# fp32 attention product and 64-row score halves in a fused cross-attention and expert block

## What was changed

The exponentials stay in fp32 and are multiplied by the values in fp32: `PH`, `PL`, `VR` and `SM` are gone, and `VB` holds 18 fp32 numbers a head and tile instead of 36 in fp16. The two score products take 64 rows of the array each, one pair of heads (`rp`) on each half and with a bank of its own, instead of one block of tokens (`b`) a bank. `QE` and `KS` have a buffer for each of the four quarters. Output turning and projecting lag three steps instead of two, the weights' split is done in halves in every step, and the routing work of the first batch is placed anew.

```diff
-        QE = sb("QE", [P, 2, 4, 8, 4, 64], F16)
-        KS = sb("KS", [P, 2, 4, 512], F16)
-        VB = sb("VB", [P, NT, HEADS, 36], F16)
+        QE = sb("QE", [P, NQ, 4, 8, 2, 64], F16)
+        KS = sb("KS", [P, NQ, 4, 512], F16)
+        VB = sb("VB", [P, NT, HEADS, 18], F32)
...
+        LAG = 3
...  # sync
-            for q in (0, 1):
+            for q in range(NQ):
                 write_parts(q)
-                sp.wait_ge(s_zeros[q], 1)
                 load_stack(q)
-            write_parts(2)
-            write_parts(3)
...
-            for q in (2, 3):
-                sp.wait_ge(s_st[1], 4 * (q - 2) + 4)
-                load_stack(q)
...  # scalar: follow(t)
-                    act.activation(P32[:, gp, :], bank[2 + gp][:, :], ACT.Exp).then_inc(s_exp[gp], 1)
-                    act.wait_ge(s_exp[gp], t + 1)
-                    act.activation(PH[:, t % 2, 512 * gp:512 * gp + 512], P32[:, gp, :], ACT.Copy).then_inc(s_ph[gp], 1)
...
-                    values(t + 1)
-                if t % 2 and t != NT - 1:
-                    weights_high(t // 2)
+                act.wait_ge(s_st, t + 1)
+                for rp in (0, 1):
+                    act.activation(P32[:, t % 2, 512 * rp:512 * rp + 512], bank[2 + rp][:, :], ACT.Exp).then_inc(s_exp[rp], 1)
+                    if rp == 0 and t != NT - 1:
+                        act.wait_ge(s_mt, t + 2)
+                        shift(t + 1)
+                high_halves(t // 2, t % 2)
...  # tensor: lead(t)
-                for b in (0, 1):
-                    mm(bank[b][:, :], identb[:, :], mask_q[:, :].unsqueeze(1).to_broadcast([P, 8, 64]), True)
-                    for rp in (0, 1):
-                        for g in range(4):
-                            sc = mm(bank[b][:, at:at + 64], QE[:, q % 2, g, 2 * (t % 4) + b, 2 * rp:2 * rp + 2, :]...,
-                                    KS[:, q % 2, g, toks], False, True)
+                for rp in (0, 1):
+                    rows = slice(64 * rp, 64 * rp + 64)
+                    mm(bank[rp][:, :], query_id[rows, :], mask_q[rows, :].unsqueeze(1).to_broadcast([64, 8, 64]), True)
+                for g in range(4):
+                    for b in (0, 1):
+                        for rp in (0, 1):
+                            rows = slice(64 * rp, 64 * rp + 64)
+                            sc = mm(bank[rp][:, at:at + 64], QE[rows, q, g, 2 * (t % 4) + b]...,
+                                    KS[rows, q, g, tok:tok + 64], False, True)
...  # tensor: products(t)
-                        mm(bank[4 + t % 2][r1:r1 + 64, at:at + 36], PH[:, t % 2, col:col + 64], VR[:, t % 4, at_v:at_v + 36],
-                           g == 0 and r < 2)
-                        pv = mm(bank[4 + t % 2][r1:r1 + 64, at:at + 18], PL[:, t % 2, col:col + 64], VR[:, t % 4, at_v:at_v + 18], False, True)
+                        pv = mm(bank[4 + t % 2][r1:r1 + 64, at:at + 18], P32[:, t % 2, col:col + 64], VB[:, t, 4 * g + r, :],
+                                g == 0 and r < 2, True)
...  # tensor: follow(t), the transposed scores
-                            st = mm(bank[2 + gp][64 * b:64 * b + 64, 256 * g2:256 * g2 + 256],
-                                    KS[:, q % 2, g, toks], QE[:, q % 2, g, 2 * (t % 4) + b, :, :]..., False, True)
+                        for rp in (0, 1):
+                            rows = slice(64 * rp, 64 * rp + 64)
+                            st = mm(bank[2 + rp][64 * b:64 * b + 64, P * g:P * g + P], KS[rows, q, g, tok:tok + 64],
+                                    QE[rows, q, g, 2 * (t % 4) + b]..., False, True)
...
-                if t == NT - 1:
-                    count(0)
...  # behind the steps
-            project(NT - 1)
+            for t in range(NT - LAG + 1, NT):
+                turn_output(t)
+                project(t)
+            count(0)
...  # vector: normalise(t)
-                step(dve.tensor_reduce(SM[:, :, :], pv.rearrange("p v (k w) -> p v w k", k=2), AX.X, ALU.add))
...  # vector: follow(t)
-                if t == NT - 4:
+                if t == NT - 1:
+                    choose(0)
+                if t > 0:
+                    normalise(t - 1)
+                if t >= LAG:
+                    after_attention(t - LAG)
+                if t == NT - 6:
                     norm_scale(tiles(BATCHES[0]))
-                if t == NT - 3:
+                if t == NT - 5:
                     norm_apply(XN2[:, 0:4, :], X2, 0, s_xn2)
...
-                    expert_rows(0)
-                    dve.tensor_tensor(PL[:, t % 2, half], P32[:, gp, :], PH[:, t % 2, half], ALU.subtract).then_inc(s_pl[gp], 1)
...
-                if t == NT - 1:
-                    places(0)
+                if t in (NT - 3, NT - 2):
+                    q = t - (NT - 3)
+                    expert_rows(q)
...  # vector, behind the steps
-            after_attention(NT - 2)
-            after_attention(NT - 1)
+            after_attention(NT - LAG)
+            places(0)
+            for t in range(NT - LAG + 1, NT):
+                after_attention(t)
             norm_scale(tiles(BATCHES[1]))
-            expert_rows(1)
```

More of the change, by code:

```diff
@@ L151, in flamingo_gated_block @@
         X2 = C
[L152 removed]
+        O = sb("O", [P, 4, D], F32)
         OT = xT[:, 0, 0:2 * P].rearrange("p (a n) -> p a n", a=2)
@@ L239, in flamingo_gated_block @@
         s_parts = [sem(f"s_parts{i}") for i in range(NQ)]
-        s_stack = [sem("s_stack0"), sem("s_stack1")]
-        s_sc = [sem("s_sc0"), sem("s_sc1")]
+        s_stack = [sem(f"s_stack{i}") for i in range(NQ)]
+        s_sc = sem("s_sc")
         s_max = sem("s_max")
@@ L292, in flamingo_gated_block @@
         s_out = sem("s_out")
-        N_CONST = 12
+        N_CONST = 13
         BATCHES = ((0, 1), (2, 3))
@@ L316, in load_expert, with gate_or_up, down_chunks, staged_down @@
                           Wd[bass.ds(e, 1)].rearrange("o (c p) n -> p (o c) n", p=P)).then_inc(s_ws[par], 16)
+        def gate_or_up(e, k, low):
+            at = e * EW + 2 * H * low + H * k
+            return WE[:, at:at + H]
+        def down_chunks(e, k, low):
+            return down_half(e, low)[:, 2 * k:2 * k + 2, :]
+        def staged_down(e, k):
+            return WS[:, e % 2, 2, :].rearrange("p (h n) -> p h n", h=HC)[:, 2 * k:2 * k + 2, :]
         OCOL = 288
@@ L428, in _ @@
             diagonal(ident)
-            halves = [QE[:, v].rearrange("p g s r t -> p (g s r t)").bitcast(F32) for v in (0, 1)]
-            pool.memset(halves[0], 0.0).then_inc(s_zeros[0], 1)
+            stacks = [QE[:, q].rearrange("p g s r t -> p (g s r t)").bitcast(F32) for q in range(NQ)]
+            pool.memset(stacks[0], 0.0).then_inc(s_zeros, 1)
             pool.memset(ident16[:, :], 0.0)
-            pool.memset(identb[:, :], 0.0)
+            pool.memset(query_id[:, :], 0.0)
             pool.memset(mask_q[:, :], 0.0)
@@ L439, in _ @@
             pool.wait_ge(s_pool, 2)
-            for t in (ident16, identb):
-                diagonal(t)
+            diagonal(ident16)
+            for r in (0, 1):
+                half = query_id[64 * r:64 * r + 64, :].rearrange("p (r q) -> p r q", r=2)
+                const(pool.affine_select(out=half, in_=half, compare_op=ALU.not_equal, fill=1.0,
+                                         base=0, pattern=[[0, 2], [-1, 64]], channel_multiplier=1))
             for r in (0, 1):
@@ L459, in _, with low_halves @@
             const(pool.memset(fill[:, 2 * D:XW].bitcast(I32), N * K))
[L462 to L474, removed]
+            for q in range(1, NQ):
+                pool.memset(stacks[q], 0.0).then_inc(s_zeros, 1)
+            def low_halves(e, k):
+                pool.wait_ge(s_wh[e % 2], 2 * (e // 2) + k + 1)
+                pool.tensor_tensor(gate_or_up(e, k, 1), WS[:, e % 2, k, :], gate_or_up(e, k, 0), ALU.subtract)
+                pool.tensor_tensor(down_chunks(e, k, 1), staged_down(e, k), down_chunks(e, k, 0), ALU.subtract)\
+                    .then_inc(s_wl[e % 2], 1)
             def lead(t):
@@ L479, in follow @@
             def follow(t):
-                if t % 2 and t != NT - 1:
[L481 to L486, removed]
+                if t >= NT // 2 and t % 2:
+                    q = (t - NT // 2) // 2
+                    pool.wait_ge(s_parts[q], 112)
+                    ids(pool.iota(XHL[q][:, :, :, 2 * D:XW].bitcast(I32).rearrange("p k t o -> p k (t o)"),
+                                  pattern=[[1, K], [K * P, 4]], base=4 * K * P * q, channel_multiplier=K))
+                e = t // 2
+                low_halves(e, t % 2)
+                if t % 2 and e + 2 < E:
+                    pool.wait_ge(s_wl[e % 2], 2 * (e // 2 + 1))
+                    load_expert(pool, e + 2, e % 2)
             load_expert(pool, 0, 0)
@@ L490, in _ @@
             ids = Chain(pool, s_ids)
[L491 to L495, removed]
             attention(lead, follow)
@@ L577, in _ @@
                     act.wait_ge(s_halves, 1)
-                for b in (0, 1):
```

(187 more changed lines are left out.)

53 lines of the change are left out of this document (22 added, 31 removed).

## The computation

```python
qb = q.reshape(Bq, H, nb, 64, D)                    # blocks of 64 tokens
kc, vc = ctx(k), ctx(v)                             # the block before, and the block itself
scores = einsum('bhnrd,bhncd->bhnrc', qb, kc)
scores = where((c >= r) & (c <= r + 64) & ..., scores, -inf)
out = einsum('bhnrc,bhncd->bhnrd', softmax(scores), vc)
x = x + tanh(g_xattn) * (out @ wo.T + bo)
...
logits = layernorm(x) @ Wr + br                     # 8 experts, the best 2, softmax over them
h = silu(x @ Wg[e]) * (x @ Wu[e])                   # hidden 512
x = x + tanh(g_ffn) * sum(gate[e] * (h @ Wd[e]))
```

## Baseline

| what | before |
|---|---|
| median of 3 runs (lowest to highest) | 327.85 us (325.75 to 328.73) |
| profiled execution, its time / its span | 325.72 us / 323.9 us |
| mean granted TensorE clock | 0.818 of full |
| busy share PE / PEld / DVE / ACT / POOL | 65 / 44 / 69 / 58 / 41% |
| one regular attention step | about 5.15 us |
| `VR` copy on ACT (L612), 576 elements a partition | 0.68 us, one a step |
| `SM` sum on DVE (L1109) | 0.45 us, one a step |
| scatter to `routed` (L506) | 32, mean 0.98 us busy |

### Profiler output for the unedited kernel

One profiled execution on the slowest core, in us unless ns is written; L12 is line 12 of the kernel. 1 busy time (PEld: TensorE's weight loads), 2 busy tenths in 40 slices (PEclk: granted clock), 3 DMA queues, 4 the chain that ended last, 5 costly groups with the idle time before them and its releaser, 6 DMA issues.

```text
span 323.9 us, 6605 instructions
## 1 busy us (share of the span) xinstructions
PE 209.6 (65%) x2231; PEld 144.1 (44%) x2231; DVE 225.0 (69%) x559; ACT 186.4 (58%) x349; POOL 134.3 (41%) x151
## 2 busy tenths in 40 slices
PE   0447847788769653963610018999999999999300
PEld 0324535455547433841510003666666666666200
DVE  1888766979898998397874004777777777777336
ACT  1245728698889854542110004788888888888321
POOL 8870000624664443006767760243434343434411
PEclk9997989697997975555555556999999999999955
DMA  5664767173272230001113112111111111100084
GB/s 141 158 184 137 216 141 242 25 205 102 96 131 88 99 97 1 2 1 43 49 41 112 60 42 64 43 50 43 51 51 45 45 51 51 38 23 27 1 263 126
DMA packets 39152, 27.43 MB, mean 85 GB/s; under 512 B 16700, under 2 KB 36032, under 8 KB 39120
## 3 DMA queue, kind: packets, MB, share of 16 engines
q1 hardware_dynamic: 33792, 16.42, 19.2%
q0 software_dynamic: 4192, 10.51, 9.9%
q10 hardware_dynamic: 1136, 0.08, 0.2%
HBM read 17.07 MB, written 10.38 MB: 85 GB/s over the span
## 4 chain that ended last, share of the span: by engine, by line
PE 32%; DVE 31%; ACT 15%; issue 9%; DMA 6%; POOL 5%; SPq 1%; ACTq 0%; POOLq 0%; DVEq 0%
PE bank L703 25%; POOL routed L506 5%; DVE QE L1209 4%; DVE QE L1199 4%; ACT QE L666 4%; PE bank L914 4%; ACT QE L662 4%; ACT P L632 3%; DMA VB<-expert_out 2%; DVE MX L1100 2%; DVE X L982 2%; DMA X<-in_x_dram 2%; ACT PH L634 2%; DVE C L1217 1%; DVE PL L1136 1%
## 5 line engine op out<-in xcount | busy, mean ns | idle before, releaser
L519 POOL DMA_INDIRECT expert_out<-QE,XG x39 | 40.7, 1044 | 74.0 <-DVE QE L1205 71.1
L703 PE MATMUL bank<-WE,XGT 128*128 x234 | 59.3, 391 | 1.0 <-DVE XGT L1190 0.9
L670 ACT ACTIVATE QE<-bank 128x512 f16<-128x512 f16 x78 | 45.8, 588 | 6.3 <-PE bank L914 6.2
L662 ACT ACTIVATE QE<-bank 128x512 f32<-128x512 f32 x39 | 23.3, 597 | 38.5 <-PE bank L703 36.9
L506 POOL DMA_INDIRECT routed<-QKX,pos x32 | 31.4, 980 | 29.3 <-DVE pos L1085 20.2
L1136 DVE TENSOR_TENSOR PL<-P,PH 128x512 f16<-128x512 f32 x32 | 28.8, 911 | 11.4 <-ACT PH L634 10.9
L1199 DVE TENSOR_TENSOR QE<-QE,bank 128x512 f32<-128x512 f32 x39 | 26.8, 688 | 8.8 <-ACT QE L662 8.6
L1209 DVE TENSOR_TENSOR QE<-QE 128x512 f16<-128x512 f32 x39 | 27.0, 692 | 8.5 <-ACT QE L666 7.3
L703 PE MATMUL bank<-WE,QE 128*128 x312 | 32.1, 246 | 0.8 <-DVE QE L1205 0.8
L703 PEld LDWEIGHTS bank<-WE,XGT 128*128 128x128 f16 x234 | 21.8, 100 | 21.5 <-issue 3.5
L1190 DVE COPY XGT<-bank 128x256 f16<-128x256 f16 x39 | 11.4, 291 | 27.1 <-PE bank L884 27.1
(11 more groups left out here) (166 smaller groups left out, 453.1 us busy)
## 6 DMA issues: line engine op xcount, KB each, us to landing
parts<-QKX SPq DMA_DIRECT2D x28, 128.0 KB, 2.6
XG<-routed SPq DMA_DIRECT2D x39, 64.5 KB, 1.8
WS<-in_L_ffn_Wg_dram POOLq DMA_DIRECT2D x8, 256.0 KB, 2.9
WS<-in_L_ffn_Wu_dram POOLq DMA_DIRECT2D x8, 256.0 KB, 3.1
WS<-in_L_ffn_Wd_dram POOLq DMA_DIRECT2D x8, 256.0 KB, 4.4
KS<-parts SPq DMA_DIRECT2D x4, 512.0 KB
VB<-expert_out SPq DMA_DIRECT2D x4, 512.0 KB, 5.7
QE<-parts SPq DMA_DIRECT2D x16, 96.0 KB
```

The costliest lines, as they stand in the source:

```text
L519: pool.indirect_dma_start(out=expert_out[:, :], out_offset=bass.IndirectOffsetOnAxis(ap=XG[:, u, 2 * D:XW].bitcast(I32), axis=0), in_=YS[: ...
L662: act.activation(SG[:, s % 2, :], bank[s % 2][:, :], ACT.Silu).then_inc(s_silu, 1)
L670: return act.activation(HT[:, p, k, :], bank[4 + p][:, :].bitcast(F16)[:, H * k:H * k + H], ACT.Copy)
L703: return pe.matmul(o, a, b, start=start, stop=stop, skip_group_check=True)
```

## Forecast, written ahead of the run

VectorE and ScalarE pace the steps; unloaded, TensorE bounds them at about 4.5 us. Savings of 6.5, about 6 and about 1.5 us, less 4 at the end, net about 10 of 327.85: 318 us, range 306 to 329.

## Measured

Faster: a run takes 3.0% less time than it did.

| what | before | after |
|---|---|---|
| median of 20 runs (lowest to highest) | 327.78 us (325.17 to 329.71) | 326.49 us (316.62 to 327.61) |
| ratio after / before, 95% interval | | 0.9698 (0.9659 to 0.9737) |
| profiled execution, its time / its span | 325.72 / 323.9 us | 318.42 / 316.6 us |
| mean granted TensorE clock of that execution | 0.818 | 0.778 |

Of the 20 executions of the changed kernel five took 316.6 to 318.4 us at a mean clock of 0.778 to 0.786 and fifteen 322.3 to 327.6 us at 0.745 to 0.756, while those of before lie on one level; the ratio and the profile here are of the lower level, where the change is worth about 10 us, and in the fifteen little of that is left. 0.9698 of 327.78 us is 317.9 us. The two profiled executions differ by less, 7.3 us.

The account below looks back on a forecast made before the run.

Parts of the forecast that it names:

- what bounds the steps: Regular attention steps: VectorE and ScalarE, both some 90% busy, set the pace at about 5.15 us; unloaded, TensorE becomes the limit.
- the price of the fp32 product: TensorE, attention steps: 16 fp32 products with 64 columns take 0.11 to 0.21 us each, 1.7 to 3.4 us a step.
- the halves would be a gain: TensorE, scores and mask: the 64-row halves may give back up to 1 us of their time.
- TensorE-bound step of 4.5 us: Regular attention steps after the change: about 4.5 us each, with TensorE as the limit.
- the way to the slow side: Most of the last steps: clock stays at half, TensorE needs 9 us a step, time near 332 us; slower had 0.13.
- all three gains: Attention: ten regular steps save 6.5 us, the last six about 6 us, the start about 1.5 us.
- Ten steps: Ten regular attention steps: each saves 0.65 us, 6.5 us together.
- the last six: Last six attention steps, nearly 8 us each before: save about 6 us, as norm work meets a VectorE with room.
- the start: Start of the kernel: saves about 1.5 us of value evictions.
- the end, charged at 4 us: After attention: first batch's count and places come later, its 16 scatters start later, the second batch queues behind; costs 4 us.

## Looking back

### Why the prediction was right in its time and wrong in its steps

The forecast was 318 us, and the changed kernel came out at 0.9698 of before, 317.9 us. The main cause is the fp32 attention product: put alone into the kernel before, it took 301.9 us, a ratio of 0.9195, 26 us less. The rest of the change gives 16 of these back. That rest is the 64-row halves with four staging buffers, and a new order: a lag of three steps, the weights' split in halves, the routing work of the first batch placed anew. With the score products on 128 rows (and so two staging buffers), everything else as changed, the kernel took 310.3 us, a ratio of 0.9471, so the new order costs about 9 us and the halves with their buffers, on top, another 7. With the halves and the fp32 product alone, in the old order and with two buffers, the ratio was 0.9386: there the halves cost 6 us. Without the fp32 product, halves and new order made 337.3 us, slower than before.

- Right: what bounds the steps. The prediction had VectorE and ScalarE pace them, both some 90% busy, with the two subtractions, the two copies and the copy of the values as the load to take away. With the fp32 product alone TensorE is busy for 16.00 of 16 us and the step falls from about 5.15 to 3.77 us. In the changed kernel TensorE is busy for all of the 32 us from 44 to 76 us, VectorE for 17.1 of them.
- Wrong: the price of the fp32 product. Scaled from router products with 128 weight columns it was put at 1.7 to 3.4 us a step; it took 1.1 us at full clock. The 32 fp16 products that it replaces, put at 0.9 us, took 0.65 us in a step at full clock, so the swap costs TensorE some 0.5 us a step, and needed no halves to pay for it.
- Wrong: that the halves would be a gain, with a TensorE-bound step of 4.5 us. At equal clock they do give TensorE time back, 0.44 of the up to 1 us forecast: 3.36 us a step against 3.80 on 128 rows, both at full clock. But with them TensorE's clock stood at half from about 43 to 77 us although it was busy for all of the 32 us from 44 to 76, and steps took 5.83 us, longer than the 5.15 us of before. With 128-row products in the same order the clock was at half too, but only from about 48 to 62 us, and then full to 91. The half clock was named as the way to the slow side, but for the last steps; it came in the first ones. That the first ten steps took 4.36 us on average, near the forecast, is luck: it is a mean of steps at either level.
- Too small: all three gains. Ten steps, from step 0's exponentials to step 10's, take 43.6 us instead of 51.8, so 8.2 us were won and not 6.5; the last six, to the end of the last exponential, 28.6 instead of 39.1, so 10.6 and not 6; the start gave 2.8 instead of 1.5 us. Before, the last six steps had taken 6.5 us each, not nearly 8, and the clock had fallen to half near 118 us, not 112.
- Mis-sized, and the largest miss: the end, charged at 4 us. From the last exponential to the first scatter it is 22.0 us instead of 6.1, so 16 us were lost there. Choosing, counting and placing of the first batch all follow the last scores now, and VectorE waits 6.5 us in step 13 for row numbers of quarters that it doesn't need yet. With a wait for the own quarter only, the stretch from the last exponential to the first scatter was 14.8 us in the profiled execution, and lowest, median and highest time were each 7.3 to 8.4 us below those of the changed kernel, so this one wait is a large part of what the new order costs.

Added up, 2.8 + 8.2 + 10.6 - 15.9 = 5.7 us, which is how much earlier the first scatter is; 32 scatters then run in one row, 1.3 us apart, without the 1.7 us that GpSimd had waited for the second batch, and the span is 7.3 us shorter. The total was met because gains put too low and an end put too cheap cancelled: that is luck, not a sum that held.

On the clock, the Trainium skill, TensorE: Matmul & The Clock Gate, Part 1: The HAM clock gate, says that the throttled state is the default and that sustained activity releases it. By busy time the trace doesn't agree: TensorE was busy for 16.00 of 16 us from 60 to 76 us, and the clock was 0.50 throughout. On the halves, TensorEngine Tiling (Array Packing) of the Trainium skill, Key Properties, says that different tiles can run weight loads and products in parallel. The trace agrees: four steps' 64 products of 128 columns on 64 rows took 1.7 us, 27 ns each, where four steps' 128-row products of 256 columns took 3.6 us for 34 records, 106 ns each, twice the time for the same scores.

What makes the clock rise late with the halves stays open. That they cost time is shown in both orders; that they do it by the clock is shown in the new order by the two traces, in a pair whose staging buffers differ too. In the old order, with two buffers in both kernels, the mean clock of all runs says the same, 0.737 to 0.782 with halves against 0.832 to 0.844 without.

### What to carry to other kernels

When a change bundles one part that unloads the pacing engines with others that prepare for it, price each part by itself: here the one was worth 26 us and the others cost 16. A TensorE product that is shorter at equal clock isn't a gain until the granted clock of its stretch has been looked at, and the busy share doesn't show it: here a TensorE without a pause stood at 0.50 in some stretches and at 1.00 in others. And when steps get shorter, look at what still has to come between the last step and the next stage's start: a wait for all parts, where one would do, turns up there.

### What the runs showed of the hardware

- TensorE's clock stood at half (1.2 of 2.4 GHz) for 32 us with TensorE busy for all of them, in the changed kernel from 44 to 76 us. With all score products of one 64-row half ahead of those of the other it did so from 44 to 76 and from 79 to 92 us as well. With 128-row score products it was as busy at full clock from 66 to 91 us in the changed kernel's order, after some 14 us at half, and from 76 to 92 us in the old order, after some 7 us at half.
- The score products of a step on 64 rows made the step 3.36 us instead of 3.80 at full clock; at half clock it was 5.83 us.
- Sixteen products of an fp32 block with 64 weight columns and 18 moving columns took 1.90 us at half clock in the changed kernel's timeline (from 49.95 us), 0.12 us each, where eight fp32 products with 128 weight columns and 8 moving ones had taken 3.41 us at half clock, 0.43 us each. Why half the columns cost less than a third was not tried; the 64-column products alternate between two 64-row output parts, the others don't.
